# A new order of five engines' steps behind a scan kernel's last scan

### Which function is being tuned?

```
x = layernorm(x + selective_scan(x))            # 32 states per channel, 256 steps
x = layernorm(x + real(ifft(fft(x) @ w)) + b)   # folded into one matrix here
# time mix: products of x and its shifted rows
k, v, r = mix(x) @ Wk.T, mix(x) @ Wv.T, mix(x) @ Wr.T
kc = exp(min(k, 60));  kv = kc * v
wkv = decayed_sum(kv) + first * kv              # causal, per channel
wk  = decayed_sum(kc) + first * kc + 1e-8
x = layernorm(x + (sigmoid(r) * wkv / wk) @ Wo.T)
# ffn in 4-bit floats, blocks of 16: x, the weights and h are rounded to a grid
gate, up = fp4(x) @ fp4(Wg).T, fp4(x) @ fp4(Wu).T     # 352 wide
x = layernorm(x + fp4(silu(gate) * up) @ fp4(Wd).T)
```

### Which lines change?

Each engine's list behind the last scan is reordered so that the norms, transposes and key products of units 1 and 2 stand ahead of unit 0's denominators, gated product, third norm and quantisation. Two values banks move to the banks of the scan's sum, so PE waits for `y_sb` or `kv_ok` there. The last batch of two items becomes two of one. The idle matmuls go from 13 to 23 in this stretch. On ScalarE `h_grid(0)` goes ahead of `xq_out(2)`, and the key's second step is split off as `key_first`. The arithmetic of every value stays as it was.

```diff
--- before.py
+++ after.py
@@ -67,7 +67,7 @@
 NI = len(ITEMS)
 N0 = NI // NSEQ
 
-BATCHES = [[i, i + 1] for i in range(0, NI, 2)]
+BATCHES = [[i, i + 1] for i in range(0, NI - 2, 2)] + [[NI - 2], [NI - 1]]
 BATCH_OF = [b for b, items in enumerate(BATCHES) for _ in items]
 B0 = BATCH_OF[N0 - 1] + 1
 RED_LAG = 5
@@ -87,7 +87,7 @@
 UNIT_OF = [u for u, (_, _, n) in enumerate(UNITS) for _ in range(n)]
 
 A_BANK, B_BANK = (7, 0, 2), (4, 1, 3)
-V_BANK, V_COL = (Y_BANK[0], A_BANK[1], A_BANK[2]), (0, SEQ, SEQ)
+V_BANK, WARM_BANK = (Y_BANK[0], Y_BANK[1], Y_BANK[0]), 1
 
 G_BANK, UP_BANK = (7, 4, 0, 2), (5, 6, 1, 3)
 
@@ -423,18 +423,18 @@
                 if i == N0 + 6:
                     rsqrt(1, 0, sq2, rs2)
 
-            numerator(0)
-            gated(0)
             rsqrt(0, 1, sq1, rs1)
             rsqrt(0, 2, sq1, rs1)
             rsqrt(1, 1, sq2, rs2)
-            rsqrt(2, 0, sq3, rs3)
             rsqrt(1, 2, sq2, rs2)
-            back_on_scales(0, WGU)
+            numerator(0)
+            gated(0)
             numerator(1)
             gated(1)
+            back_on_scales(0, WGU)
             numerator(2)
             gated(2)
+            rsqrt(2, 0, sq3, rs3)
             rsqrt(2, 1, sq3, rs3)
             rsqrt(2, 2, sq3, rs3)
             back_on_scales(WGU, WQN)
@@ -559,7 +559,7 @@
 
             def gate_up_weights():
 
-                for o, b, name, n in ((wgT, UP_BANK[0], 'wgT', 5), (wuT, G_BANK[0], 'wuT', 6)):
+                for o, b, name, n in ((wgT, UP_BANK[1], 'wgT', 5), (wuT, G_BANK[0], 'wuT', 6)):
                     act.wait_ge(p_prep, n)
                     step(nc.scalar.activation(o[:, :], bank[b][:, 0:FF], ACT.Copy, scale=-1.0 / TIE_DOWN), name)
 
@@ -606,6 +606,9 @@
                 s, c = UNITS[u][0], cols(u)
                 act.wait_ge(k_min, u + 1)
                 nc.scalar.activation(kc[s][:, c], kc[s][:, c], ACT.Exp).then_inc(kc_ok, 1)
+
+            def key_first(u):
+                s, c = UNITS[u][0], cols(u)
                 act.wait_ge(kc_ok, u + 1)
                 nc.scalar.activation(kce[s][:, c], kc[s][:, c], ACT.Identity, bias=cst[:, C_EPS:C_EPS + 1],
                                      scale=cst[:, C_FIRST:C_FIRST + 1]).then_inc(kce_ok, 1)
@@ -693,27 +696,30 @@
                     x2_rows(0)
 
             x2_out(0)
-            key(0)
-            key_value_first(0)
             y_out(1)
             y_out(2)
-            gate(0)
+            key(0)
             squares1(1)
             squares1(2)
+            key_first(0)
             squares2(1)
-            squares3(0)
+            key_value_first(0)
             squares2(2)
             x2_rows(1)
-            x3_rows(0)
             x2_out(1)
             x2_rows(2)
             x2_out(2)
+            gate(0)
             key(1)
+            key_first(1)
             key_value_first(1)
             gate(1)
             key(2)
+            key_first(2)
             key_value_first(2)
             gate(2)
+            squares3(0)
+            x3_rows(0)
             x_grid(0)
             squares3(1)
             gate_up_weights()
@@ -728,8 +734,8 @@
             silu(1)
             xq_out(1)
             down_weights()
+            h_grid(0)
             xq_out(2)
-            h_grid(0)
             h_grid(1)
             silu(2)
             silu(3)
@@ -886,7 +892,7 @@
                 s, c = UNITS[u][0], cols(u)
                 dve.wait_ge(kc_ok, u + 1)
                 dve.wait_ge(v_mm, u + 1)
-                nc.vector.tensor_tensor(kv[s][:, c], kc[s][:, c], bank[V_BANK[u]][:, V_COL[u]:V_COL[u] + c.stop - c.start],
+                nc.vector.tensor_tensor(kv[s][:, c], kc[s][:, c], bank[V_BANK[u]][:, 0:c.stop - c.start],
                                         ALU.mult).then_inc(kv_ok, 1)
 
             def key_value_scan(u):
@@ -988,30 +994,29 @@
                 if i == 5:
                     positive(1)
                 if i == NI - 1:
-                    clamp(0)
                     if i in VEC_READS:
                         read(i)
+                    clamp(0)
                 if i == N0 + 6:
                     fourier_rows(0)
 
+            rounded_weights(0)
             key_scan(0)
             key_value(0)
-            denominator(0)
-            key_value_scan(0)
-            inverse(0)
-            rounded_weights(0)
-            time_mix(0)
             fourier_rows(1)
             rounded_weights(1)
             fourier_rows(2)
+            key_value_scan(0)
+            denominator(0)
+            inverse(0)
+            clamp(1)
             rounded_weights(2)
-            quantise_x(0, 0, 4)
-            clamp(1)
             key_scan(1)
             key_value(1)
             denominator(1)
             clamp(2)
             key_value_scan(1)
+            time_mix(0)
             inverse(1)
             key_value(2)
             key_scan(2)
@@ -1020,6 +1025,7 @@
             time_mix(1)
             inverse(2)
             time_mix(2)
+            quantise_x(0, 0, 4)
             quantise_x(0, 4, X_STEPS)
 
             quantise_x(1, 0, 4)
@@ -1178,8 +1184,9 @@
             def gate_up_transposes():
 
                 pe.wait_ge(w_pool, 3)
+                pe.wait_ge(kv_ok, 2)
+                weights(bank[UP_BANK[1]], [(f, P, wq[0:n, j * P:(j + 1) * P], n) for j, (f, n) in enumerate(FCH)])
                 pe.wait_ge(x3_ok, TILES_TO[0])
-                weights(bank[UP_BANK[0]], [(f, P, wq[0:n, j * P:(j + 1) * P], n) for j, (f, n) in enumerate(FCH)])
                 weights(bank[G_BANK[0]], [(f, P, wq[0:n, (NFT + j) * P:(NFT + j + 1) * P], n) for j, (f, n) in enumerate(FCH)])
 
             def down_transposes():
@@ -1216,7 +1223,11 @@
             def value_product(u):
                 c = cols(u)
                 pe.wait_ge(x2T_ok, u + 1)
-                product(1, bank[V_BANK[u]][:, V_COL[u]:V_COL[u] + c.stop - c.start], u, v_mm)
+                if u == 1:
+                    pe.wait_ge(y_sb, NU)
+                if u == 2:
+                    pe.wait_ge(kv_ok, 1)
+                product(1, bank[V_BANK[u]][:, 0:c.stop - c.start], u, v_mm)
 
             def key_product(u):
                 c = cols(u)
@@ -1293,28 +1304,31 @@
             x2_transpose(0)
             key_product(0)
             value_product(0)
-            for b in range(summed, len(BATCHES)):
+            for b in range(summed, len(BATCHES) - 1):
                 reduce_batch(b)
             gate_product(0)
+            reduce_batch(len(BATCHES) - 1)
             centred(1)
             centred(2)
-            keep_warm(4, Y_BANK[1])
-            time_mix_rows(0)
-            keep_warm(5, Y_BANK[1])
+            keep_warm(12, WARM_BANK)
             x2_transpose(1)
-            keep_warm(1, Y_BANK[1])
+            key_product(1)
             value_product(1)
-            key_product(1)
             x2_transpose(2)
+            key_product(2)
             gate_product(1)
             value_product(2)
-            key_product(2)
             gate_product(2)
+            time_mix_rows(0)
             gate_up_transposes()
-            keep_warm(3, Y_BANK[1])
+            pe.wait_ge(kv_ok, NU)
+            keep_warm(4, V_BANK[2])
             time_mix_rows(1)
+            keep_warm(2, V_BANK[2])
             time_mix_rows(2)
+            keep_warm(3, V_BANK[2])
             xq_transpose(0)
+            keep_warm(2, V_BANK[2])
             gate_up(0)
             gate_up(1)
             xq_transpose(1)
```

### What does the profiler show before the change?

One profiled execution on the slowest core, in us unless ns is written; L12 is line 12 of the kernel. 1 busy time (PEld: TensorE's weight loads), 2 busy tenths in 40 slices (PEclk: granted clock), 3 DMA queues, 4 the chain that ended last, 5 costly groups with the idle time before them and its releaser, 6 DMA issues.

```text
span 112.9 us, 1709 instructions; the slowest of 8 cores (111.4 to 112.9 us)
## 1 busy us (share of the span) xinstructions
PE 83.6 (74%) x527; PEld 50.1 (44%) x527; DVE 95.2 (84%) x155; ACT 65.1 (58%) x199; POOL 73.5 (65%) x100
## 2 busy tenths in 40 slices
PE   5979868876797696756468796774973597897960
PEld 4548745332652352412123263542862254455760
DVE  5359999999999999999999999984989787399700
ACT  4078656929978685674655406554087654345471
POOL 3413528999999967689976871899825622244651
PEclk9999999999769999999955799999999557999997
DMA  2982210000111000000000000000000000000011
GB/s 50 228 288 72 57 47 12 0 6 3 47 35 38 23 9 0 0 0 0 0 0 0 0 6 0 0 0 3 0 0 0 0 3 0 6 0 0 0 46 46
DMA packets 3081, 2.89 MB, mean 26 GB/s; under 512 B 512, under 2 KB 2688, under 8 KB 3072
## 3 DMA queue, kind: packets, MB, share of 16 engines
q1 hardware_dynamic: 3072, 2.78, 9.3%
HBM read 1.73 MB, written 0.26 MB: 18 GB/s over the span
## 4 chain that ended last, share of the span: by engine, by line
DVE 36%; POOL 20%; PE 14%; issue 13%; ACT 6%; DMA 5%; SPq 2%; POOLq 1%; DVEq 0%
PE bank L1047 12%; DVE hh L830 12%; DVE bank L822 9%; POOL pp L357 7%; DMA first<-in_first 3%; POOL rstd L367 2%; SPq L297 2%; POOL wn L414 2%; POOL ve L365 2%; DMA du<-part 2%; DVE bank L930 1%; DVE xsc L926 1%; DVE rec L905 1%; POOL part L328 1%; POOL rest L338 1%
## 5 line engine op out<-in xcount | busy, mean ns | idle before, releaser
L357 POOL TENSOR_TENSOR pp<-hh,crep 128x512 f32<-128x512 f32 x31 | 39.1, 1270 | 10.0 <-DVE hh L830 8.9
L830 DVE TENSOR_TENSOR_SCAN hh<-av,bank 128x512 f32<-128x512 f32 x32 | 38.6, 1208 | 0.0
L483 ACT ACTIVATE av<-bank,asc 128x255 f32<-128x255 f32 x64 | 26.5, 470 | 15.4 <-PE bank L1047 15.3
L1047 PE MATMUL bank<-du,sel 128*128 128x256 bf16 x104 | 19.7, 301 | 10.4 <-DVE hh L830 9.6
L822 DVE TENSOR_TENSOR bank<-bank,brep 128x512 f32<-128x512 f32 x32 | 21.5, 676 | 0.1
L1047 PEld LDWEIGHTS bank<-du,sel 128*128 128x128 bf16 x104 | 8.2, 104 | 23.7 <-DVE hh L830 14.9
L1047 PE MATMUL bank<-idle 128*128 128x512 bf16 (+1 forms) x47 | 11.8, 391 | 1.2 <-DVE idle L753 1.2
L1047 PE MATMUL bank<-pp,first 128*32 128x256 f32 x128 | 11.3, 436 | 1.0 <-DVE pp L839 1.0
L1047 PE MATMUL bank<-x2T,wmix 128*128 128x128 f32 (+1 forms) x36 | 6.4, 321 | 2.4 <-ACT x2T L602 2.4
L1047 PEld LDWEIGHTS bank<-idle 128*128 128x128 bf16 x47 | 5.2, 114 | 4.5 <-DVE idle L753 1.2
L1047 PE MATMUL bank<-part,selp 128*128 128x256 bf16 x48 | 5.7, 273 | 1.6 <-DVE hh L830 1.2
(11 more groups left out here) (165 smaller groups left out, 168.3 us busy)
## 6 DMA issues: line engine op xcount, KB each, us to landing
du<-part SPq DMA_DIRECT2D x24, 32.0 KB, 1.9
mat<-in_mats SPq DMA_DIRECT2D x1, 640.0 KB, 7.9
wq<-in_wq SPq DMA_DIRECT2D x1, 560.0 KB, 6.6
first<-in_first SPq DMA_DIRECT2D x1, 269.0 KB, 3.7
out_rows<-yo SPq DMA_DIRECT2D x4, 64.0 KB, 1.6
first<-in_first SPq DMA_DIRECT2D x1, 222.0 KB, 3.9
```

Source lines behind the costliest of these rows:

```text
L357: nc.gpsimd.tensor_tensor(seqs(pp[i % NH][:, :]), seqs(hh[i % NH][:, :]), slots(crep, i), ALU.mult).then_inc(read_g, 1)
L483: ins = nc.scalar.activation(a[:, k, 1:SEQ], dt[:, k, 1:SEQ], ACT.Exp, scale=asc[:, g:g + 1])
L830: nc.vector.tensor_tensor_scan(hh[i % NH][:, :], av[i % NB][:, :], bank[U_BANK[i % NU_BANK]][:, :], 0.0, ALU.mult, ALU.add).then_inc(state ...
L1047: return nc.tensor.matmul(o, lhsT, rhs, start=start, stop=stop, **kw)
```

### How long did it take before?

| what | value |
|---|---|
| median of 3 runs | 114.79 us (114.36 to 114.82) |
| the profiled execution: its time, its span | 114.7 us, 112.9 us (slowest of 8 cores, 111.4 to 112.9) |
| VectorE (DVE) busy | 95.2 us, 84% |
| TensorE (PE) busy | 83.6 us, 74% |
| GpSimd (POOL) busy | 73.5 us, 65% |
| ScalarE (ACT) busy | 65.1 us, 58% |
| granted TensorE clock over the execution, slowest core | 0.918 |

### What was expected?

Behind the last scan VectorE was taken as scarcest, with much time lost to waits. About 5 us of gains, mostly given back to sequence 0's late quantisation, summed to minus 0.3 to 0.4 us: 114.4 us, range 112.7 to 116.1 us.

### What happened to the run time?

The edit cost 3.8% of the run time.

| | before | after |
|---|---|---|
| median | 114.75 us | 119.08 us (118.92 to 119.12, 4 runs) |
| ratio, 95% interval | 1 | 1.0379 (1.0350 to 1.0408) |
| span of the slowest core in the profiled run | 112.9 us (core 7) | 117.3 us (core 1; the others 115.7 to 116.7) |
| busy DVE, PE, POOL, ACT | 95.2, 83.6, 73.5, 65.1 us | 96.6, 87.5, 72.5, 65.4 us |

The change costs 4.3 us, 3.8%. Of TensorE's 3.9 us of additional work 3.6 are idle matmuls (11.8 us before, 15.4 after, in the costliest groups of the profile page).

The account below looks back on a forecast made before the run.

Parts of the forecast that it names:

- Sequence 1's first tile leaves earlier: Behind the last scan: the first transposed tile of sequence 1 leaves near 75.6 us, some 2.3 us earlier than before.
- VectorE works through the keys, inverses and gated products with little idling, to about 85.5 us: Behind that tile: VectorE does this work for both sequences almost without waits, until about 85.5 us.
- Sequence 0's norm rows come near 87.2 us, behind the weight steps: The price: the norm follows GpSimd's weight steps (3.3 us), one sum and one product; rows almost ten us later than before.
- The opposite way named in the prediction: Weight steps hold VectorE's second-tile scans and sums; norm rows near 88.3 us, end at 115.8 us; slower by over 0.5%: 0.30.
- Gate and up products start near 91.5 us: Behind sequence 0's norm rows and the quantisation of x on three engines: these products start near 91.5 instead of 89.6 us.
- The idle matmuls hold the clock, so the products take 2.8 instead of 5.0 us: Second gain, in gate and up products: if idle matmuls hold 2.4 GHz, about 2.8 us instead of 5.01 us.
- The first SiLU near 94.4 us: Behind gate and up products: table load and the last tile's grid hold it to about 94.4 us, 1.5 us later than before.
- the moved grid step near 97.0 us: Third gain: the grid step, before at 98.02 us behind the last transposed x tile, can run near 97.0 us.
- the third hidden product near 99.2 us: The third tile's hidden product needs the second grid step and its SiLU, near 99.2 us; it was at 99.53 us before.

### Why was the prediction wrong?

The forecast was 114.4 us with a range of 112.7 to 116.1 us; the kernel took 119.08 us. It is read here step by step.

**The main cause of the outcome** is work in TensorE's list ahead of the time-mix rows of sequence 1: six transposes of the up weight that wait for sequence 0's third norm rows, since they overwrite the bank of those rows, and four idle matmuls. The transposes stood there before too, with three idle matmuls, and cost nothing, because those norm rows came at 77.41 us; the change moved the norm rows to 87.81 us, behind the last operand of the time-mix rows (85.98 us), and left the transposes in front. In the chain of the changed kernel that is one piece of 4.17 us, all at a granted clock of 0.50. With the same instructions in another order, time-mix rows first, the kernel took 116.71 us, 1.4% over the kernel before instead of 3.8%; so the order of this list is 2.4 points of the 3.8, about 2.7 us. Six idle matmuls alone, left out, gave 1.9 of these points.

**The second cause** is where GpSimd's two weight steps (1.80 and 1.49 us) now stand: ahead of the numerator of the last tile and of sequence 0's norm factor. With the steps cut to 16 of 768 columns the changed kernel took 1.2% more than the kernel before; the kernel before gained 1.6% from the same cut. So the steps cost 2.6% in the new order and 1.6% in the old, and the move itself about one point, 1.2 us; the intervals of the four times leave this between nothing and two points. With the list turned and the steps cut, the kernel took 1.1% less than the kernel before, no better than the old order with the steps cut (1.6% less). The 2.4 points and the one point make 3.4 of the 3.8; the rest, 0.4 points, is within the intervals. That both losses lie in one chain, one behind the other, is shown by the run with both edits, whose gain is their sum (4.9 points beside 2.6 and 2.4).

**Sequence 1's first tile leaves earlier.** It was forecast near 75.6 us and left at 76.10 us on a core whose last scan ended 0.56 us later. Right, and 1.8 us earlier than before (2.4 us counted from the last scan); it bought nothing, because what set the end was the way behind sequence 0's late norm.

**VectorE works through the keys, inverses and gated products with little idling, to about 85.5 us.** It was done with them at 87.21 us, 0.6 of it for the later scan. The rest is less than the 2.65 us for which its two last scans were held.

**Sequence 0's norm rows come near 87.2 us, behind the weight steps.** They came at 87.81 us, again 0.6 us for the later scan. The steps ran from 81.94 to 85.31 us, as forecast (81.2 to 84.6). The opposite way named in the prediction, that they would hold VectorE's scans, happened: 1.96 and 1.65 us for scans that took 0.50 and 0.46 us. But it did not bring the rows to 88.3 us on its own: GpSimd's own list was busy until 85.31 us, and it waited only 0.43 us more for the scan. So that way, priced at 115.8 us, happened in its first half only, and most of the loss lay elsewhere. (The prediction read VectorE's quotient before as ending where the weight step ended; it ended at 81.81 us, 0.3 us behind it.)

**Gate and up products start near 91.5 us.** This is the step that failed. They started at 95.41 us, 3.9 us late (0.6 of it from the later scan). The forecast let "the quantisation of x behind it on three engines" run as fast as VectorE, ScalarE and GpSimd could, and gave TensorE's list no time at all between the norm rows and those products. Yet the list has a wait for the norm rows in front of them, then six transposes, and the diff adds to the three idle matmuls there until they are four, two, three and two; none of it started before the norm rows were out. From 88.49 to 95.37 us TensorE was busy nearly without a break: the quantised x was ready at 91.71 us and its transposes started at 94.56 us. In the same way the list held back the third norm of sequence 1's first tile, whose squares started 4.88 us behind sequence 0's norm rows, and from there the chain of waits went on to the third hidden product. The kernel exceeded the forecast by 4.7 us, and this step holds most of it: 2.7 us came back when the rows were put first.

**The idle matmuls hold the clock, so the products take 2.8 instead of 5.0 us.** The size came out, 2.63 us at full clock, but not in the way forecast, so this is partly luck. The idle matmuls did not hold the clock: it had fallen to 0.50 between 83 and 84 us, when TensorE waited 3.2 us for the weight steps, and it came back between 92 and 94 us with them (0.59 in that stretch) as well as with six of them left out (0.63). What was missed is the price: four of them ran at half the clock on the chain, 1.91 us. Nor was the gain on the chain: the first hidden product waited at the end for VectorE, which had just quantised the last tile (98.50 us), not for TensorE.

**The first SiLU near 94.4 us, the moved grid step near 97.0 us, the third hidden product near 99.2 us.** All came late, by 3.2, 4.2 and 4.6 us: the first two SiLUs from 97.64 us, the grid at 101.21 us, the hidden product at 103.83 us. From the start of the gate and up products to the third hidden product 7.7 us were forecast and 8.4 measured, so these steps inherit the failed one and add 0.7 us. (The prediction called 94.4 us 1.5 us later than before; the first SiLU before started at 92.36 us, so it was 2.0 us.) The moved grid step did lose its wait for the transposed x tile: it now starts right behind GpSimd's quotient, which ended at 101.18 us.

The Trainium skill's page "SBUF — State Buffer", section "Who interferes with whom", says that a VectorE instruction with two inputs in SBUF contends with a GpSimd instruction that reads SBUF. The traces agree: the scans that read two SBUF tensors took 1.96 and 1.65 us beside the weight steps and 0.47 and 0.46 us with these cut, while the key-value product, whose second input lies in PSUM, took 0.23 us in both. That product started 0.02 us ahead of the first weight step, so it is a weak test of the other side.

### What carries over to other kernels?

An engine's list is a queue: when an instruction in it waits for something late, everything behind it becomes late too, however ready it is. A reorder does this without touching the instruction: the transposes' wait for the norm rows was free while these came at 77.41 us and held the chain when they came at 87.81 us. So price each engine's list, not only the busiest one's, and walk it from every wait that is new, or whose event moves, to the next instruction that others need. Idle matmuls are safe only where TensorE would otherwise wait; ahead of real work and at a clock that has already fallen, they cost nearly twice their usual time: nine of them took 3.74 us at a granted clock of 0.50 with the list turned, and 2.11 us at 1.00 with the weight steps made small as well. And a long GpSimd operation that reads SBUF needs a place where neither its own queue nor VectorE's instructions beside it are on the chain.

### What did the runs show of the hardware?

A scan on VectorE is held by a GpSimd operation even when the scan is short: 1.96 us instead of 0.50 us beside an operation of 1.80 us, and the next scan 1.65 us beside the next operation of 1.49 us. Each scan ended 0.2 to 0.3 us behind the GpSimd operation beside it, and with that operation cut to 16 columns the scans took 0.47 and 0.46 us.

An instruction of VectorE with a single tensor input can be held too. In the kernel before, the scale of sequence 0's quantisation took 1.45 us beside the first weight step and ended 0.02 us behind it; with the steps of that kernel cut to 16 columns it took 0.18 us.

```profile
78.52 1.45 DVE L926 TENSOR_SCALAR xsc<-xam 128x16 f32<-128x16 f32 x1
```

In the changed kernel the granted clock fell from 1.00 to 0.50 while TensorE had no matmul (82.1 to 85.4 us), and it was still 0.50 in the stretch from 90 to 92 us, in which TensorE was busy throughout; from 94 to 96 us it was 1.00. Leaving six idle matmuls out of that stretch did not delay its return. With the list turned and the steps cut, the clock stayed at 1.00 from the last scan to the end of TensorE's work; with either edit alone it fell to 0.50 (from 84 us with the steps cut, from 86 us with the list turned).
